# VectorE products and weighings over four value channels in place of two, with one copy DMA for the four, and rank rows made in copies

## Chip, cores and metric

The kernel runs on the 8 cores of one Trainium2 chip. Each core computes 2 of 16 sequences of 128 tokens (256 tokens, 512 features), and the cores exchange nothing. The metric is the device time of the slowest core in microseconds. A group of channels is called by its number, 0 to 15.

## What is computed

Two blocks in a row. The first is a recurrent block (32 heads of 16 channels) with a gated normalization and a channel mixer; the second has two cross attentions and a feed-forward layer. The change lies in the first:

```python
xxx = jnp.tanh((xa + sx * maa_x) @ maa_w1).reshape(b, l, 5, DM)      # DM = 32
xxx = jnp.einsum('blfd,fde->blfe', xxx, maa_w2)
xm = xa[:, :, None] + sx[:, :, None] * (maa_stack + xxx)
xk, xw, xv, xr, xg = (xm[:, :, j] for j in range(5))
w = jnp.exp(-jnp.exp(time_decay + jnp.tanh(xw @ td_w1) @ td_w2))     # td_w1: E x 64
r, k, v = xr @ Wr.T, xk @ Wk.T, xv @ Wv.T                            # by heads
...
def step(s, rkvw):
    a = k_t[..., :, None] * v_t[..., None, :]
    out = jnp.einsum('bhi,bhij->bhj', r_t, u * a + s)
    s = a + w_t[..., :, None] * s
```

The state s of a head is 16 key channels by 16 value channels.

## The kernel before

All tensors stand with features in the 128 partitions (C = 4 chunks of 8 heads) and the 256 tokens along a row. Five programs, one per engine, are written by hand and are kept apart by semaphores; each engine runs its own in the order written.

**Ahead of the recurrence.** TensorE averages for the norm, makes the first keys and values of the attention as filler, then the low-rank products: `mix1` (line 1038) makes 128 rows for four of the mixes and 32 rows for the gate's mix, ScalarE takes tanh, and `mix_products` (line 946, its products at lines 956 and 959) multiplies with `mix2` (four groups of 32 rows, taken by two mixes in turn) and `mix2g` (32 rows). The decay goes through `td1` (line 1053, 64 rows out) and `td2` (line 1059, 64 rows in), and ScalarE makes two exponentials of it (lines 697 and 699). Then the projections V, K and R follow (line 934), and of G the first chunk (line 1004). The constants `mix1`, `mix2`, `mix2g`, `td1` and `td2` are loaded by SP (line 623) among the first weights.

**The recurrence.** A state row is one value channel j of a head over time: s_j(t) = w(t) s_j(t-1) + k(t) v_j(t), scanned by VectorE. A partition holds a key channel, so the values of a head have to be in all 16 partitions of the head. V is stored to `v_home` in HBM (line 635), and SP copies two value channels of a chunk at a time into all partitions (`repeat_values`, line 599; its DMA is line 607), which `v_rep`, a ring of four buffers, takes. The 64 value rows of the kernel (4 chunks by 16) go in pairs p = 0 to 31 and groups of four u = 0 to 15. For a pair VectorE multiplies keys and copied values (`inflow_pair`, line 789), scans two rows (`scan_pair`, line 799) and multiplies by r (`weigh_pair`, line 807). In the loop at line 866 the product of pair p, the scans of p - 1 and the weighing of p - 2 follow each other. Two pairs run ahead; between them stand r u k (line 858) for TensorE (line 1066) and its use (line 864). `inflow` and `states` have two buffers of four rows each; GpSimd sets the first column of `inflow` from the state (line 654). TensorE reads a group of four out once it is weighed (line 1085, its position is set by `READ_LAG` = 4 pairs) between filler products of keys and values (`RECUR_PRODUCTS`).

**SP's order.** A copy waits until the product four pairs earlier is done. Behind every second pair from p = 3 stands one 512 KB load of weights (`LOAD_BESIDE`), which shares SP's queue and the DMA engines.

**After it** come the group norm, the output projection, the channel mixer and the attention. They use TensorE, and the change does not touch them.

Of the kernel before, what the change touches and what calls it, by code (L numbers as in the profile page):

```python
# [8 lines left out]
ALU = mybir.AluOpType  # L9
# [49 lines left out]
REP_RING = 4  # L59
# [413 lines left out]
def recurrent_programs(nc, s, psum, sb, early_sb, sem, ins, v_home):  # L473
# [46 lines left out]
    th, th_g, tw = spare[:, 0:N], spare[0:DM, N:2 * N], spare[0:DD, 2 * N:3 * N]  # L520
# [26 lines left out]
    v_repeated = [sem(f"v_repeated{i}") for i in range(REP_RING)]  # L547
# [51 lines left out]
    def repeat_values(sp, p):  # L599

        c, q = divmod(p, PC)
# [4 lines left out]
        rows = v_home[c, :, :].rearrange("(h j) t -> h (j t)", j=RS)[:, 2 * q * N:2 * q * N + 2 * N]  # L606
        sp.dma_start(v_rep[p % REP_RING][:, :, :].rearrange("p j t -> p (j t)"),
                     rows.unsqueeze(1).broadcast_to([CH, RS, 2 * N])).then_inc(v_repeated[p % REP_RING], 16)
# [36 lines left out]
    def gpsimd(pool):  # L645
# [4 lines left out]
        for u in range(NU):  # L650
            c, q = divmod(u, NJ)
            if u >= 2:
                pool.wait_ge(scanned, (u - 1) * 2)
            nc.gpsimd.tensor_copy(inflow[u % 2][:, :, :, 0], state0[:, c, q * JQ:q * JQ + JQ, :]).then_inc(first_set, 1)

    def scalar(act):
        def read_out(c):
            act.wait_ge(read_mm, PC * (c + 1))
# [29 lines left out]
        nc.scalar.activation(th_g, BB[1][0:DM, :], ACT.Tanh).then_inc(rank_tanh, 1)  # L688
        s.key_out(act, 2)
        act.wait_ge(td_mm, 1)  # L690
        nc.scalar.activation(tw, BB[0][0:DD, :], ACT.Tanh).then_inc(td_tanh, 1)
# [84 lines left out]
    def vector(dve):  # L776
# [8 lines left out]
        def inflow_pair(p):  # L785
            c = p // PC
            dve.wait_ge(first_set, p // 2 + 1)
            dve.wait_ge(v_repeated[p % REP_RING], 16 * (p // REP_RING + 1))
            nc.vector.tensor_tensor(pair_of(inflow, p)[:, :, :, 1:L],
                                    seqs(k_t, c)[:, :, 0:L - 1].unsqueeze(1).broadcast_to([P, 2, GB, L - 1]),  # L790
                                    v_rep[p % REP_RING][:, :, :].rearrange("p j (b t) -> p j b t", b=GB)[:, :, :, 0:L - 1], ALU.mult
                                    ).then_inc(inflow_ready, 1)

        def scan_pair(p):
            dve.wait_ge(inflow_ready, p + 1)
            if p >= RECUR_RING:
                dve.wait_ge(read_mm, p - RECUR_RING + 1)
            for j in range(2):
                scan = nc.vector.tensor_tensor_scan(pair_of(states, p)[:, j, :],
                                                    decay[:, p // PC, :, :].rearrange("p b t -> p (b t)"),  # L800
                                                    pair_of(inflow, p)[:, j, :, :].rearrange("p b t -> p (b t)"), 0.0,
# [3 lines left out]
        def weigh_pair(p):  # L805
            dve.wait_ge(scanned, p + 1)
            nc.vector.tensor_tensor(pair_of(states, p), pair_of(states, p), both(r_t[:, p // PC, :]), ALU.mult
                                    ).then_inc(weighted, 1)

# [41 lines left out]
        for p in range(AHEAD):  # L851
            inflow_pair(p)
        for p in range(AHEAD):
            scan_pair(p)
# [5 lines left out]
        for p in range(AHEAD):  # L860
            weigh_pair(p)
# [4 lines left out]
        for p in range(AHEAD, NP + 2):  # L866
            if p < NP:
                inflow_pair(p)
# [54 lines left out]
    def tensor(pe):  # L923
# [22 lines left out]
        def mix_products(*some):  # L946

            for c in range(C):
                for n in some:
# [8 lines left out]
                    else:  # L958
                        mm = nc.tensor.matmul(MIX_B[n][c], mix2g[:, c * P:c * P + P], th_g, start=True, stop=True)
# [74 lines left out]
        for done, dst, cols in ((0, BB[0], slice(0, P)), (1, BB[1][0:DM, :], slice(P, 5 * DM))):  # L1034
# [9 lines left out]
        for n, f in enumerate(MIXES):  # L1044
# [4 lines left out]
            if f == MIX_W:  # L1049
                head_part(s.early_value, 2, 0)  # L1050
                pe.wait_ge(mixed, 1)
                for c in range(C):
                    mm = nc.tensor.matmul(BB[0][0:DD, :], td1[:, c, :], m[n % 2][:, c, :], start=c == 0, stop=c == C - 1)
# [4 lines left out]
                for c in range(C):  # L1058
                    nc.tensor.matmul(BB[c], td2[:, c * P:c * P + P], tw, start=True, stop=True).then_inc(td_mm, 1)
# [11 lines left out]
        for p in range(NP + READ_LAG):  # L1071
            for n in range(RECUR_PRODUCTS[p], RECUR_PRODUCTS[p + 1]):
                early_product(n)
            if p >= READ_LAG and (p - READ_LAG) % 2:
# [5 lines left out]
                pe.wait_ge(weighted, p - READ_LAG + 1)  # L1080
# [3 lines left out]
                for b in range(JQ):  # L1084
                    mm = nc.tensor.matmul(READ_B[c % 2][b * QUAD:b * QUAD + QUAD, :], sel_r[:, q, :],
                                          pair_of(states, p - READ_LAG - 1 + b // 2)[:, b % 2, :],
                                          start=q == 0, stop=q == NJ - 1)
                mm.then_inc(read_mm, 2)
# [587 lines left out]
```

## Time and profile before

| | |
|---|---|
| Time, median of 3 runs | 449.58 us (448.34, 449.58, 497.2) |
| Profiled execution | 450.49 us |
| Its span, slowest core (core 5) | 448.7 us |
| Spans of all cores | 444.4 to 448.7 us |
| Busy: PE, weight load, DVE, ACT, POOL | 423.0, 371.1, 290.1, 213.6, 16.0 us |
| Mean granted clock of TensorE, core 5 | 0.977 |

PE is TensorE, DVE VectorE, ACT ScalarE, POOL GpSimd; SPq is SP's queue of DMA issues. The span is the time from the first to the last instruction of the core; 1.8 us lie around it in the profiled execution. The recurrence lies from 51 to 145 us. A duration is from an instruction's start to the end of its last write, so the next of the same engine can start before it: where instructions follow each other, starts are compared. In the chain of waits a line is a piece of the chain of work that ended last.

### The profile page before, as it was taken

What the parts mean: (1) busy time and instruction counts of PE and PEld (TensorE: products, weight loads), DVE (VectorE), ACT (ScalarE), POOL (GpSimd) and SP (SyncE); (2) the same over time, 40 slices, a digit from 0 to 9 for tenths busy, and PEclk for the clock granted to TensorE, in tenths of its full rate; (3) what the DMA queues carried; (4) which work ended last, traced back from release to release, by engine and by line L of the source; (5) the groups of instructions that cost most, each with busy time, mean ns of one, the idle gap of its engine ahead of it and who ended that gap; (6) DMA issues with size and microseconds to landing.
All of it is one profiled execution on the core that took longest, in us unless ns stands there. A gap on an engine that the chain in (4) does not pass through costs nothing.

```text
span 448.7 us, 7375 instructions; the slowest of 8 cores (444.4 to 448.7 us)
## 1 busy us (share of the span) xinstructions
PE 423.0 (94%) x2776; PEld 371.1 (83%) x2776; DVE 290.1 (65%) x559; ACT 213.6 (48%) x518; POOL 16.0 (4%) x22
## 2 busy tenths in 40 slices
PE   6999999999986999999999999898999999989996
PEld 5867887775664788888899999796998999869995
DVE  3633287999997548345667766676677665465552
ACT  1514221222231625505767666656676674466651
POOL 0000001332110000000000000000000000000000
PEclk8989998999999999899999999999999999999999
DMA  7999566667775021123055336350353456305301
GB/s 184 340 324 311 168 184 182 203 209 217 214 211 163 9 86 48 50 91 95 0 144 181 101 121 201 113 176 3 106 178 95 107 176 175 109 4 182 95 1 48
DMA packets 20946, 62.88 MB, mean 140 GB/s; under 512 B 2352, under 2 KB 3504, under 8 KB 20912
## 3 DMA queue, kind: packets, MB, share of 16 engines
q1 hardware_dynamic: 20912, 62.42, 45.7%
q8 instruction: 23, 0.38, 0.4%
q14 instruction: 11, 0.09, 0.1%
HBM read 61.36 MB, written 1.05 MB: 139 GB/s over the span
## 4 chain that ended last, share of the span: by engine, by line
PE 73%; DVE 11%; DMA 8%; ACT 5%; issue 2%; SPq 0%; DVEq 0%; ACTq 0%
PE psum L1436 15%; PE psum L1382 13%; PE psum L934 11%; DMA r_v_rep<-v_home 6%; PE psum L434 5%; PE psum L450 4%; PE psum L1399 3%; PE psum L1418 3%; PE psum L403 3%; PE psum L419 3%; PE psum L943 2%; PE psum L1004 2%; DVE w_lo L335 2%; ACT w_hi L329 1%; PE psum L1484 1%
## 5 line engine op out<-in xcount | busy, mean ns | idle before, releaser
L335 DVE TENSOR_TENSOR w_lo<-raw,w_hi 128x1024 fp32r<-128x1024 f32 x60 | 72.6, 1219 | 5.8 <-ACT w_hi L329 3.4
L329 ACT ACTIVATE w_hi<-raw 128x1024 fp32r<-128x1024 f32 x60 | 62.3, 1055 | 0.0
L1382 PE MATMUL psum<-a_h_hi,w_hi 128*128 128x256 f32 x192 | 57.5, 299 | 1.9 <-DVE a_h_lo L339 1.3
L1436 PE MATMUL psum<-a_c_hi,w_hi 128*128 128x256 f32 x192 | 54.5, 284 | 3.9 <-DVE a_c_lo L339 2.5
L1436 PE MATMUL psum<-a_c_hi,w_lo 128*128 128x256 f32 x192 | 54.0, 281 | 0.0
L1382 PE MATMUL psum<-a_h_lo,w_hi 128*128 128x256 f32 x192 | 53.9, 281 | 0.0
L1382 PE MATMUL psum<-a_h_hi,w_lo 128*128 128x256 f32 x192 | 53.9, 281 | 0.0
L1436 PE MATMUL psum<-a_c_lo,w_hi 128*128 128x256 f32 x192 | 53.9, 281 | 0.0
L434 PE MATMUL psum<-r_ctx,whole 128*128 128x256 f32 x160 | 41.5, 393 | 0.0
L1436 PEld LDWEIGHTS psum<-a_c_hi,w_hi 128*128 128x128 f32 x192 | 36.4, 189 | 5.1 <-issue 3.8
L450 PE MATMUL psum<-raw,r_ctx 128*128 128x256 f32 x160 | 40.2, 387 | 0.0
L1382 PEld LDWEIGHTS psum<-a_h_hi,w_hi 128*128 128x128 f32 x192 | 36.4, 189 | 4.3 <-DVE a_h_lo L339 2.5
L434 PEld LDWEIGHTS psum<-r_ctx,whole 128*128 128x128 f32 x160 | 29.9, 193 | 8.8 <-issue 5.1
L1382 PEld LDWEIGHTS psum<-a_h_lo,w_hi 128*128 128x128 f32 x192 | 36.4, 190 | 0.0
L1436 PEld LDWEIGHTS psum<-a_c_lo,w_hi 128*128 128x128 f32 x192 | 36.4, 189 | 0.0
L1436 PEld LDWEIGHTS psum<-a_c_hi,w_lo 128*128 128x128 f32 x192 | 36.3, 189 | 0.0
L1382 PEld LDWEIGHTS psum<-a_h_hi,w_lo 128*128 128x128 f32 x192 | 36.3, 189 | 0.0
L450 PEld LDWEIGHTS psum<-raw,r_ctx 128*128 128x128 f32 x160 | 28.8, 192 | 5.9 <-issue 2.5
L376 ACT ACTIVATE k<-psum,k_bias 128x256 f32<-128x256 f32 x32 | 15.1, 471 | 34.3 <-PE psum L434 33.1
L1218 ACT ACTIVATE a_c_hi<-psum,cols 128x256 fp32r<-128x256 f32 x32 | 15.2, 475 | 22.7 <-PE psum L1418 22.7
L1285 DVE TENSOR_REDUCE a_row_max<-psum 128x2 f32<-128x256 f32 x32 | 13.5, 423 | 18.4 <-PE psum L1399 18.4
L1204 ACT ACTIVATE a_prob<-psum,a_neg_max 128x128 f32<-128x128 f32 x64 | 22.8, 363 | 5.2 <-DVE a_neg_max L1289 5.1
(174 smaller groups left out, 848.9 us busy)
## 6 DMA issues: line engine op xcount, KB each, us to landing
raw<-in_weights SPq DMA_DIRECT2D x78, 512.0 KB, 3.8
whole<-in_weights SPq DMA_DIRECT2D x18, 512.0 KB, 11.0
r_v_rep<-v_home SPq DMA_DIRECT2D x32, 256.0 KB
x<-in_x SPq DMA_DIRECT2D x1, 512.0 KB, 5.5
r_ctx<-in_ctx SPq DMA_DIRECT2D x1, 512.0 KB, 6.9
v_home<-r_gate SPq DMA_DIRECT2D x4, 128.0 KB
out<-x SPq DMA_DIRECT2D x2, 256.0 KB, 2.1
r_mix<-in_mix SPq DMA_DIRECT2D x1, 320.0 KB, 8.8
```

Of the source, the lines that this page charges most:

```text
L329: nc.scalar.activation(w_high[slot][:, :], raw[slot][:, :], ACT.Copy).then_inc(w_hi, 1)
L335: nc.vector.tensor_tensor(w_low[slot][:, :], raw[slot][:, :], w_high[slot][:, :].bitcast(F32), ALU.subtract).then_inc(w_lo, 1)
L376: nc.scalar.activation(k_s[u][:, :], K_B, ACT.Identity, bias=k_bias[:, u:u + 1]).then_inc(k_out, 1)
L403: mm = nc.tensor.matmul(K_B, wp[a][:, off + c * P:off + c * P + P], kv[b][:, c, :], start=c == 0 and i == 0, stop=c == C - 1 and i == len( ...
L434: mm = nc.tensor.matmul(K_B, early(unit)[:, off:off + P], ctx[:, c, :], start=c == 0, stop=c == C - 1)
L450: mm = nc.tensor.matmul(V_B, ctx[:, c, s * L:s * L + L], early(unit)[:, c * 2 * K:c * 2 * K + 2 * K], start=False, stop=c == C - 1)
L934: mm = nc.tensor.matmul(banks[c], s.early(unit)[:, off:off + P], inputs[n][:, kc, :], start=kc == 0, stop=kc == C - 1)
L1204: nc.scalar.activation(prob[b2][:, b, :], S_B[:, b * L:b * L + L], ACT.Exp, scale=SCALE, bias=neg_max[b2][:, b:b + 1], accum_out=row_sum[b ...
L1218: nc.scalar.activation(c_s[g % 2][0][:, :], CTX_B, ACT.Identity, bias=v_gone[:, g:g + 1]).then_inc(c_hi, 1)
L1285: nc.vector.tensor_reduce(row_max[b2][:, :], S_B.rearrange("p (s t) -> p s t", s=GB), AX_X, ALU.max).then_inc(max_ready, 1)
L1382: mm = nc.tensor.matmul(dst, wp[a][:, off + c * P:off + c * P + P], src[b][:, c, :], start=c == 0 and i == 0, stop=c == C - 1 and i == len ...
L1436: mm = nc.tensor.matmul(out_bank(c), wp[a][:, PIECE + c * P:PIECE + c * P + P], src[b][:, :], start=False, stop=last and c % 2 == 1 and i ...
```

## The change

`inflow_quad`, `scan_quad` and `weigh_quad` take four value channels at a time. VectorE's order becomes: products of group u + 1 behind the scans of group u, then the weighing of group u. `v_rep` has two buffers of four channels, and a copy of four channels is one DMA of 512 KB; it waits for the product two groups earlier. The semaphores count groups. The four constants of the two rank products hold copies: `td1` makes its 64 rows twice, `td2` stands twice, the second part of `mix1` makes the gate's 32 rows four times and `mix2g` stands four times; the two products that use them take another copy's rows for each next matmul (`rows`), and the gate's chunks run in the order 0, 2, 1, 3. A rank product of a group of rows is the same as before.

```diff
-REP_RING = 4
@@
-                          (("r_mix1", [P, C, 5 * DM]), ("r_td1", [P, C, DD]), ("r_td2", [DD, E]))]
-    v_rep = [early_sb(f"v_rep{i}", [P, 2, N]) for i in range(REP_RING)]
+                          (("r_mix1", [P, C, 2 * P]), ("r_td1", [P, C, 2 * DD]), ("r_td2", [P, E]))]
+    v_rep = [early_sb(f"v_rep{i}", [P, JQ, N]) for i in range(2)]
-    mix2g = early_sb("mix2g", [DM, E])
+    mix2g = early_sb("mix2g", [P, E])
@@
-        if p >= REP_RING:
-            sp.wait_ge(inflow_ready, p - REP_RING + 1)
+        c, q = divmod(u, NJ)
+        if u >= 2:
+            sp.wait_ge(inflow_ready, u - 1)
@@
-                     rows.unsqueeze(1).broadcast_to([CH, RS, 2 * N])).then_inc(v_repeated[p % REP_RING], 16)
+                     rows.unsqueeze(1).broadcast_to([CH, RS, JQ * N])).then_inc(v_repeated[u % 2], 16)
@@
         for p in range(NP):
-            repeat_values(sp, p)
+            if p % 2 == 0:
+                repeat_values(sp, p // 2)
@@
+        def inflow_quad(u):
+            c = u // NJ
+            dve.wait_ge(first_set, u + 1)
+            dve.wait_ge(v_repeated[u % 2], 16 * (u // 2 + 1))
+            nc.vector.tensor_tensor(inflow[u % 2][:, :, :, 1:L],
+                                    seqs(k_t, c)[:, :, 0:L - 1].unsqueeze(1).broadcast_to([P, JQ, GB, L - 1]),
+                                    v_rep[u % 2][:, :, :].rearrange("p j (b t) -> p j b t", b=GB)[:, :, :, 0:L - 1],
+                                    ALU.mult).then_inc(inflow_ready, 1)
+        def scan_quad(u):
+            dve.wait_ge(inflow_ready, u + 1)
+            if u >= 2:
+                dve.wait_ge(read_mm, u - 1)
...
+        def weigh_quad(u):
+            dve.wait_ge(scanned, u + 1)
+            nc.vector.tensor_tensor(states[u % 2][:, :, :], states[u % 2][:, :, :],
+                                    r_t[:, u // NJ, :].unsqueeze(1).broadcast_to([P, JQ, N]), ALU.mult
@@
-        for p in range(AHEAD, NP + 2):
-            if p < NP:
-                inflow_pair(p)
-            if AHEAD <= p - 1 < NP:
-                scan_pair(p - 1)
-            if p - 2 >= AHEAD:
-                weigh_pair(p - 2)
+        inflow_quad(1)
+        for u in range(1, NU):
+            scan_quad(u)
+            if u + 1 < NU:
+                inflow_quad(u + 1)
+            weigh_quad(u)
@@
-            for c in range(C):
+            for c in (range(C) if some != (4,) else (0, 2, 1, 3)):
@@
-                        mm = nc.tensor.matmul(MIX_B[n][c], mix2g[:, c * P:c * P + P], th_g, start=True, stop=True)
+                        rows = slice(c // 2 * DM, c // 2 * DM + DM)
+                        mm = nc.tensor.matmul(MIX_B[n][c], mix2g[rows, c * P:c * P + P], th_g[rows, :], start=True,
+                                              stop=True)
@@
-                    nc.tensor.matmul(BB[c], td2[:, c * P:c * P + P], tw, start=True, stop=True).then_inc(td_mm, 1)
+                    rows = slice(c % 2 * DD, c % 2 * DD + DD)
+                    nc.tensor.matmul(BB[c], td2[rows, c * P:c * P + P], tw[rows, :], start=True, stop=True
+                                     ).then_inc(td_mm, 1)
@@
-        "mix1": r("maa_w1").reshape(C, P, 5 * DM).transpose(1, 0, 2),
+        "mix1": np.concatenate([maa_w1[:, :, :P]] + [maa_w1[:, :, P:]] * 4, 2),
-        "mix2g": r("maa_w2")[4],
-        "td1": r("td_w1").reshape(C, P, DD).transpose(1, 0, 2),
-        "td2": r("td_w2"),
+        "mix2g": np.concatenate([r("maa_w2")[4]] * 4),
+        "td1": np.concatenate([td_w1] * 2, 2),
+        "td2": np.concatenate([r("td_w2")] * 2),
```

VectorE in the recurrence, before, from the use of r u k (line 864) on: L789 is the product, L799 a scan, L807 the weighing; `r_sx` and `r_m1` are the two state buffers (a scan is printed as SCALAR_TENSOR_TENSOR).

```order
L864 TENSOR_TENSOR r_og<-psum,r_gate 128x256 x4
L789 TENSOR_TENSOR r_inflow1<-r_k_t,r_v_rep2 128x4x127
L789 TENSOR_TENSOR r_inflow1<-r_k_t,r_v_rep3 128x4x127
L799 SCALAR_TENSOR_TENSOR r_m1<-r_decay,r_inflow1 128x256 x2
L789 TENSOR_TENSOR r_inflow0<-r_k_t,r_v_rep0 128x4x127
L799 SCALAR_TENSOR_TENSOR r_m1<-r_decay,r_inflow1 128x256 x2
L807 TENSOR_TENSOR r_m1<-r_m1,r_r_t 128x512
L789 TENSOR_TENSOR r_inflow0<-r_k_t,r_v_rep1 128x4x127
L799 SCALAR_TENSOR_TENSOR r_sx<-r_decay,r_inflow0 128x256 x2
L807 TENSOR_TENSOR r_m1<-r_m1,r_r_t 128x512
```

The same place now:

```order
L863 TENSOR_TENSOR r_og<-psum,r_gate 128x256 x4
L789 TENSOR_TENSOR r_inflow1<-r_k_t,r_v_rep1 128x8x127
L799 SCALAR_TENSOR_TENSOR r_m1<-r_decay,r_inflow1 128x256 x4
L789 TENSOR_TENSOR r_inflow0<-r_k_t,r_v_rep0 128x8x127
L807 TENSOR_TENSOR r_m1<-r_m1,r_r_t 128x1024
L799 SCALAR_TENSOR_TENSOR r_sx<-r_decay,r_inflow0 128x256 x4
```

The scans of group 2 (into `r_sx`) stand behind one narrow weighing of group 1 before, and behind its whole weighing now.

SP at the start of the recurrence, before, from the store of the values on: `r_v_rep` rows are the copies, `whole` and `raw` rows weight loads.

```order
L635 DMA v_home<-r_gate 4x32x256 x4
L607 DMA r_v_rep0<-v_home 128x1x512
L607 DMA r_v_rep1<-v_home 128x1x512
L607 DMA r_v_rep2<-v_home 128x1x512
L607 DMA r_v_rep3<-v_home 128x1x512
L309 DMA whole2<-in_weights 128x1024
```

The same place now:

```order
L634 DMA v_home<-r_gate 4x32x256 x4
L606 DMA r_v_rep0<-v_home 128x1x1024
L606 DMA r_v_rep1<-v_home 128x1x1024
L308 DMA whole2<-in_weights 128x1024
L606 DMA r_v_rep0<-v_home 128x1x1024
L308 DMA raw2<-in_weights 128x1024
```

The loads keep their places between the groups; each copy is one row of twice the length.

## Rows read from the trace of the kernel before

**Rows 1.** Chain of waits, core 5, 0 to 200 us: start, length, what.

```profile
36.23 2.03 PE psum L1059 x8
38.26 1.93 PE psum L956 x16
...
47.29 1.92 PE psum L959 x8
...
65.49 2.10 PE psum L1066 x8
...
74.95 0.67 PE psum L1085 x8
...
101.88 8.95 DMA r_v_rep<-v_home
...
129.24 10.35 DMA r_v_rep<-v_home
...
143.32 1.19 DVE r_m L807 x2
144.52 0.04 issue
144.56 0.68 PE psum L1085 x8
```

**Rows 2.** VectorE in order of time: start, length, line, what, count, idle before it and releaser.

```profile
60.70 0.69 DVE L789 TENSOR_TENSOR r_inflow<-r_k_t,r_v_rep 128x508 f32<-128x508 f32 x1 [0.83 <-DMA r_v_rep<-v_home]
61.30 2.43 DVE L799 TENSOR_TENSOR_SCAN r_sx<-r_decay,r_inflow 128x256 f32<-128x256 f32 x4
63.65 1.65 DVE L858 SCALAR_TENSOR_TENSOR r_m<-r_r_t,r_vec,r_k_t 128x256 f32<-128x256 f32 x4
...
75.75 1.27 DVE L799 TENSOR_TENSOR_SCAN r_sx<-r_decay,r_inflow 128x256 f32<-128x256 f32 x2 [2.04 <-PE psum L1085]
...
98.20 0.68 DVE L807 TENSOR_TENSOR r_sx<-r_sx,r_r_t 128x512 f32<-128x512 f32 x1
98.79 0.69 DVE L789 TENSOR_TENSOR r_inflow<-r_k_t,r_v_rep 128x508 f32<-128x508 f32 x1
99.38 1.28 DVE L799 TENSOR_TENSOR_SCAN r_m<-r_decay,r_inflow 128x256 f32<-128x256 f32 x2
100.57 0.68 DVE L807 TENSOR_TENSOR r_sx<-r_sx,r_r_t 128x512 f32<-128x512 f32 x1
...
139.68 0.69 DVE L789 TENSOR_TENSOR r_inflow<-r_k_t,r_v_rep 128x508 f32<-128x508 f32 x1 [1.57 <-DMA r_v_rep<-v_home]
...
181.62 1.22 DVE L343 TENSOR_TENSOR kv_lo<-r_ctx,kv_hi 128x1024 fp32r<-128x1024 f32 x1
182.75 1.22 DVE L335 TENSOR_TENSOR w_lo<-raw,w_hi 128x1024 fp32r<-128x1024 f32 x1
```

**Rows 3.** SP's queue in order of time, same columns: store, first copies, four later pairs.

```profile
46.50 2.43 SPq L635 DMA_DIRECT2D v_home<-r_gate  x4
51.52 3.42 SPq L607 DMA_DIRECT2D r_v_rep<-v_home  x4
...
78.23 2.95 SPq L607 DMA_DIRECT2D r_v_rep<-v_home  x2
...
82.96 2.95 SPq L607 DMA_DIRECT2D r_v_rep<-v_home  x2
...
101.88 2.97 SPq L607 DMA_DIRECT2D r_v_rep<-v_home  x2
...
126.88 2.94 SPq L607 DMA_DIRECT2D r_v_rep<-v_home  x2
```

**Rows 4.** Windows, core 5: length, busy PE, PEld, DVE, ACT, POOL; clock, DMA share, GB/s.

```profile
10.00:30.00 20.00, 20.00 (x89) 15.18 (x87) 8.44 (x19) 7.71 (x18) 0.00 (x0) 0.87 1.01 337
...
75.00:110.00 35.00, 34.68 (x195) 24.69 (x192) 34.25 (x58) 7.33 (x18) 10.85 (x7) 0.99 0.70 211
```

**Rows 5.** Cores: span and mean granted clock.

```profile
core 5: 448.7 us, clock 0.977
core 6: 444.6 us, clock 0.980
```

More of the change, by code:

```diff
@@ L546, in recurrent_programs @@
     v_stored = [sem(f"v_stored{i}") for i in range(C)]
-    v_repeated = [sem(f"v_repeated{i}") for i in range(REP_RING)]
+    v_repeated = [sem(f"v_repeated{i}") for i in range(2)]
     zero_ready, zeroed, warm_ready = sem("zero_ready"), sem("zeroed"), sem("warm_ready")
@@ L597, in both, with repeat_values @@
         return t.unsqueeze(1).broadcast_to([P, 2, N])
-    def repeat_values(sp, p):
-        c, q = divmod(p, PC)
-        if p >= REP_RING:
-            sp.wait_ge(inflow_ready, p - REP_RING + 1)
+    def repeat_values(sp, u):
+        c, q = divmod(u, NJ)
+        if u >= 2:
+            sp.wait_ge(inflow_ready, u - 1)
         if q == 0:
             sp.wait_ge(v_stored[c], 16)
-        rows = v_home[c, :, :].rearrange("(h j) t -> h (j t)", j=RS)[:, 2 * q * N:2 * q * N + 2 * N]
-        sp.dma_start(v_rep[p % REP_RING][:, :, :].rearrange("p j t -> p (j t)"),
-                     rows.unsqueeze(1).broadcast_to([CH, RS, 2 * N])).then_inc(v_repeated[p % REP_RING], 16)
+        rows = v_home[c, :, :].rearrange("(h j) t -> h (j t)", j=RS)[:, JQ * q * N:JQ * q * N + JQ * N]
+        sp.dma_start(v_rep[u % 2][:, :, :].rearrange("p j t -> p (j t)"),
+                     rows.unsqueeze(1).broadcast_to([CH, RS, JQ * N])).then_inc(v_repeated[u % 2], 16)
     def sync(sp):
@@ L652, in gpsimd @@
             if u >= 2:
-                pool.wait_ge(scanned, (u - 1) * 2)
+                pool.wait_ge(scanned, u - 1)
             nc.gpsimd.tensor_copy(inflow[u % 2][:, :, :, 0], state0[:, c, q * JQ:q * JQ + JQ, :]).then_inc(first_set, 1)
@@ L657, in read_out @@
         def read_out(c):
-            act.wait_ge(read_mm, PC * (c + 1))
+            act.wait_ge(read_mm, NJ * (c + 1))
             nc.scalar.activation(og[:, c, :], READ_B[c % 2], ACT.Copy).then_inc(og_ready, 1)
@@ L687, in scalar @@
         act.wait_ge(rank_mm, 2)
-        nc.scalar.activation(th_g, BB[1][0:DM, :], ACT.Tanh).then_inc(rank_tanh, 1)
+        nc.scalar.activation(th_g, BB[1], ACT.Tanh).then_inc(rank_tanh, 1)
         s.key_out(act, 2)
         act.wait_ge(td_mm, 1)
-        nc.scalar.activation(tw, BB[0][0:DD, :], ACT.Tanh).then_inc(td_tanh, 1)
+        nc.scalar.activation(tw, BB[0], ACT.Tanh).then_inc(td_tanh, 1)
         s.early_value_out(act, 2)
@@ L783, in blend @@
                                                   in1=src[:, c, :, 1:L + 1], op0=ALU.mult, op1=ALU.add)
[L785 to L801, printed above, removed]
+        def inflow_quad(u):
[6 more added lines that the diff above has]
+                                    ALU.mult).then_inc(inflow_ready, 1)
@@ L802, in scan_pair @@
+        def scan_quad(u):
+            dve.wait_ge(inflow_ready, u + 1)
+            if u >= 2:
+                dve.wait_ge(read_mm, u - 1)
+            for j in range(JQ):
+                scan = nc.vector.tensor_tensor_scan(states[u % 2][:, j, :],
+                                                    decay[:, u // NJ, :, :].rearrange("p b t -> p (b t)"),
+                                                    inflow[u % 2][:, j, :, :].rearrange("p b t -> p (b t)"), 0.0,
                                                     ALU.mult, ALU.add)
@@ L850, in vector @@
         dve.wait_ge(proj_out, 3 * C)
-        for p in range(AHEAD):
-            inflow_pair(p)
-        for p in range(AHEAD):
-            scan_pair(p)
+        inflow_quad(0)
+        scan_quad(0)
         dve.wait_ge(proj_mm, 3 * C)
@@ L859, in vector @@
                                            op0=ALU.mult, op1=ALU.mult).then_inc(ruk_ready, 1)
-        for p in range(AHEAD):
-            weigh_pair(p)
+        weigh_quad(0)
         for c in range(C):
@@ L1033, in tensor @@
         pe.wait_ge(t_dev, 1)
-        for done, dst, cols in ((0, BB[0], slice(0, P)), (1, BB[1][0:DM, :], slice(P, 5 * DM))):
+        for done, dst, cols in ((0, BB[0], slice(0, P)), (1, BB[1], slice(P, 2 * P))):
             for c in range(C):
@@ L1052, in tensor @@
                 for c in range(C):
-                    mm = nc.tensor.matmul(BB[0][0:DD, :], td1[:, c, :], m[n % 2][:, c, :], start=c == 0, stop=c == C - 1)
+                    mm = nc.tensor.matmul(BB[0], td1[:, c, :], m[n % 2][:, c, :], start=c == 0, stop=c == C - 1)
                 mm.then_inc(td_mm, 1)
@@ L1079, in tensor @@
                     pe.wait_ge(og_ready, c - 1)
-                pe.wait_ge(weighted, p - READ_LAG + 1)
+                pe.wait_ge(weighted, (p - READ_LAG) // 2 + 1)
                 if q == 1:
```

12 lines of the change are left out of this document (5 added, 7 removed).

## The prediction, made before the changed kernel ran

> **What bounds the kernel now.** I read the chain of waits first, then the queues of VectorE and of SP in order of time, then two windows. The chain for the first 200 us is TensorE without a gap until read-out 0 (line 1085, 74.95 us), then the recurrence: VectorE rows in turn with transfers that copy value rows into every partition, 8.95 us and 10.35 us in the two pieces shown, until VectorE's last weighing at 143.32 us lets TensorE read the last four channels at 144.56 [rows 1]. After that TensorE carries the chain, and nothing there depends on this change, so the span moves by as much as the end of the last weighing, 144.51 us (143.32 + 1.19). To see why VectorE is late, look at its queue [rows 2]: between 98.20 and 100.57 us one pair of channels takes 2.37 us, with no gap: weighing 98.20 to 98.79 (0.59 from start to start), inflow product 98.79 to 99.38 (0.59), two scans 99.38 to 100.57 (1.19). Four channels cost 4.73 us (2 x 2.365). Its gaps name two others: 2.04 us for TensorE's read-out 0 before the scans of group 2 (75.75 us; groups of four channels are counted 0 to 15), and waits for the value copies, 0.83 us at group 0 and 1.57 us at the last pair (139.68). So VectorE sets the pace with the transfers close behind. SP's queue shows how close [rows 3]: the copies of a group go out 4.73 us after those before (78.23, 82.96) while VectorE alone paces, but from 101.88 to 126.88 us five groups take 25.00 us, 5.00 each. There the copies pace.
>
> **The merged VectorE operations.** Removed are 16 inflow products and 16 weighings out of 32 and 32; the 64 scans stay. A 1024-element subtraction of two fp32 tensors takes 1.13 us to the next one's start (181.62 to 182.75) [rows 2]; two of 512 take 2 x 0.59 = 1.18. I take 1.13 for the wide weighing and 1.12 for the wide product (1016 elements), so a group costs 1.12 + 4 x 0.59 + 1.13 = 4.61 us in place of 4.73: 0.12 us less. From group 2's scans to the end there are 14 groups of scans, 14 weighings and 13 products: 14 x 2.36 + 14 x 1.13 + 13 x 1.12 = 63.4 us. Before, that stretch held the same scans, 29 narrow weighings and 26 narrow products (14 x 2.36 + 55 x 0.59 = 65.5 us) and its waits made it 144.51 - 75.75 = 68.76 us. One narrow weighing less stands in it because the new order weighs all of group 1 ahead of the wait for read-out 0. Two places have an operation directly behind the one that feeds it (group 0, last weighing): 0.1 us each, the difference between the wide row's 1.22 us duration and its 1.13 us pitch. The sum without waits for copies is 63.6 us.
> The Trainium skill (VectorE: DVE Perf Modes, section "The TRN2 errata — SBUF-src ops pay a fixed extra latency per instruction") says that each instruction pays a fixed term, and gives (N+151)/0.96 ns for an fp32 two-tensor operation. An estimate by that page is 0.157 us per merge, so the 27 merges of this stretch would give 4.2 us. The trace's starts lie closer than its durations, so the row decides: 0.05 or 0.06 us per merge.
>
> **The copies.** One transfer of 512 KB takes the place of two of 256 KB; the bytes are the same. It goes out when the product two groups earlier ends, and all of it must land before the next use: 2 x 4.61 - 1.12 = 8.1 us, where each half had 4 x 2.365 - 0.59 = 8.9. A copy is never seen at 512 KB. Bounds: if the pieces cost by bytes, the pace of a late group stays at 5.00 us, the last copy lands where it did (139.6) and the gain is nothing: the tail behind the last copy even grows, from 4.8 us (139.68 to 144.51) to 1.12 + 1.13 + 2.36 + 0.1 + 1.13 = 5.8, since the weighing of group 14 now stands behind the product of group 15, and the end is 145.4. If half as many, twice as long pieces bring the pace under 4.61 us, no copy is waited for. The weight loads are pieces of 4 KB: at 10 to 30 us they move 337 GB/s at a DMA share of 1.01, while copies (2 KB pieces) and loads together move 211 GB/s at 0.70, which is 301 GB/s at a full share [rows 4]. Pieces of 2 KB are thus some 10% dearer. Over 78.23 to 126.88 us ten groups took 4.87 us each; with half the bytes being copies I take 4.75 for the new pace. Group 2's scans start at 76.4 us (next part), so group 3's product at 78.8, and group 15's twelve groups later at 135.8; of the 1.57 us by which the last copy was late I leave 0.4, and with the tail of 5.8 us the last weighing ends at 142.0.
>
> **The start.** Two terms oppose each other. TensorE: two products with 64 and 32 rows get their rows on alternate row groups. Eight rows of line 1059 take 2.03 us and eight of line 959 1.92, 0.25 each; sixteen of line 956, which already alternate, take 1.93, or 0.12 each [rows 1]. At that rate both save 1.0 us; I leave out 0.5 of it for ScalarE's exponentials, which stand between the first of them and the next projection: 1.5 us earlier at line 1066. The wider first products have as many instructions and columns: nothing. DMA: the constants grow by 640 KB (192 + 192 + 128 + 128). The queue is full from the start (share 1.01), and at 337 GB/s this is 1.9 us for all behind it; the store of values, issued at 46.50, comes through at 51.5, when the first copy goes out [rows 3]. I take 1.5 us later for group 0, product at 62.2 instead of 60.70. Scans end at 62.2 + 1.12 + 0.1 + 2.36 = 65.8, where line 858 started at 63.65. TensorE wants its first product at 65.49 and could have had it at 64.0; with 0.41 us for the first of line 858's four it gets it at 66.2, 0.7 late. The bounds are 1.5 us early (copies on time) and 2 us late. Read-out 0 moves with it, from 75.62 (74.95 + 0.67) to 76.3, and the 2.04 us gap takes up VectorE's part. With 63.6 us behind it the end would be 140.0 if no copy were late and 145.4 if the copies kept their pace: I take the 142.0 above.
>
> **The sum.** 144.5 - 142.0 = 2.5 us. The profiled execution took 450.49 us, span 448.7 and 1.8 around it: 448.0. The median of the runs, 449.58, lies 0.9 under it: 447.1 us. Other cores, such as core 6 with 444.6 us against core 5 with 448.7 [rows 5], have an earlier end already; the slowest counts.
>
> **Rivals.**
> The copies hold their pace. For it: from 101.88 us on VectorE waits for them and their time to landing is 9 to 10 us though the DMA share is only 0.70, so some of the sixteen engines are full while others idle. Against it: larger pieces. Then the end is the 145.4 us of the bound above, and the time 449.6 + 0.9 = 450.5.
> By the Trainium skill (DMA: Bandwidth & Descriptors, section "Why a DMA increments its semaphore by 16 and not by 1") a transfer spreads over the largest number of engines up to 16 that divides the slowest dimension of both sides; that is 8 here, before and after, and a group puts 64 KB of copies and 32 KB of loads on each of those. By that rule, at the 337 GB/s of sixteen engines, a group takes 4.67 us, an estimate between the two paces above.
> Slower: group 0 is the place. If the 640 KB delay the first copy by the full 1.9 us, the 512 KB copy needs 1 us more than its first half did, and group 2's copy, released later too, is late for its product by another 1 to 2 us, then the start loses 2 to 3 us with the copies pacing as above: end at 146.5 to 147.5, 452.1 us. It decides from the point where the first product starts after 63.5. Against it: at 78.23 to 82.96 us no copy held VectorE.
> All of it comes: copies under 4.61 us per group and TensorE's 1.5 us kept, read-out 0 done at 74.1 and end at 137.7 to 139: 443.5 us. Against it: one core's worst engine is enough to hold the time.
> That the alternate rows do not run together at 64 rows is possible too; it costs only the 1.5 us of the start, 0.5 us here, as the copy is later anyway.
>
> **How the numbers follow.** Forecast 0.5, copies hold 0.22, slower 0.13, all 0.15. The likeliest's own range is 445.5 to 448.7. For 8 in 10 I go up to 451.0, which takes in the second case and the edge of the third, and down to 444.3. A change of over 2%, about 9 us, the smallest that a measurement of this kernel tells from none, is more than the best case gives and three times what the worst costs: 0.03 faster, 0.94 the same, 0.03 slower.
>
> **What would show it.** Right: wide products and weighings with a pitch of 1.12 and 1.13 us; 4.61 us per group; eight rows of the two rank products in 1.0 us; the first product at 62, read-out 0 near 76; gaps before products of 1 to 2 us in all; end at 142. Wrong: copies issued 4.9 us or more apart (the second case), a first product past 63.5 (the third), or a last weighing under 139.5 (the fourth). The forecast is wrong altogether if the span and the end of the last weighing do not move together.

## The result, and the profile after

The changed kernel took 462.28 us (median of 5 runs, 455.37 to 496.56) against 449.58 us before (5 runs, 447.32 to 497.2): a ratio of 1.0208, 95% interval [1.013, 1.0287]. The ratio goes by the fast runs alone, of the changed kernel 455.37 and 460.87 us, and leaves out the one near 497 us, where half of the cores had a granted clock near 0.82, and those of 462.28 (the profiled one) and 463.95 us, which were over 1.5% above the fastest at the usual clock. Measured again (e9), the ratio was 1.0139 [1.0091, 1.0187]. So it is slower, and whether by 2% the intervals leave open; 447.1 us was forecast.

The profiled execution took 462.28 us, span 460.4 us. The cores [rows 5] now lie far apart at like clocks:

```profile
core 3: 458.7 us, clock 0.980
...
core 5: 444.0 us, clock 0.984
core 6: 460.4 us, clock 0.980
```

Before, the cores stood within 4.3 us; now 16.4 us lie between core 5, which is faster than any core before, and core 6. Which core is last changes from run to run. The chain of waits of core 6 answers to [rows 1]:

```profile
39.03 5.82 PE psum L932 x26
45.35 9.96 DMA v_home<-r_gate
55.32 9.38 DMA r_v_rep<-v_home
...
74.74 8.93 DMA r_v_rep<-v_home
83.76 1.23 DVE r_inflow L789
85.00 10.92 DMA r_v_rep<-v_home
96.02 1.23 DVE r_inflow L789
97.26 8.52 DMA r_v_rep<-v_home
...
140.37 11.31 DMA r_v_rep<-v_home
...
156.51 1.24 DVE r_m L807
157.79 0.68 PE psum L1087 x8
```

From 45 us to the end of the recurrence the chain is a copy, the product that takes it, the next copy that this product releases, and so on. VectorE's scans, which stood between the copies before, are hardly in it. The last weighing ends at 157.75 us (156.51 + 1.24); 142.0 was forecast. Behind it lie 302.6 us (460.4 - 157.75), where 304.2 lay before (448.7 - 144.5). So the whole loss stands ahead of that point, and the chain there is copies. VectorE there, answering to [rows 2]:

```profile
64.83 1.22 DVE L789 TENSOR_TENSOR r_inflow<-r_k_t,r_v_rep 128x1016 f32<-128x1016 f32 x1 [7.57 <-DMA r_v_rep<-v_home]
...
79.96 2.44 DVE L799 TENSOR_TENSOR_SCAN r_sx<-r_decay,r_inflow 128x256 f32<-128x256 f32 x4 [0.54 <-PE psum L1087]
...
105.87 1.22 DVE L789 TENSOR_TENSOR r_inflow<-r_k_t,r_v_rep 128x1016 f32<-128x1016 f32 x1
107.01 1.22 DVE L807 TENSOR_TENSOR r_sx<-r_sx,r_r_t 128x1024 f32<-128x1024 f32 x1
108.14 2.43 DVE L799 TENSOR_TENSOR_SCAN r_m<-r_decay,r_inflow 128x256 f32<-128x256 f32 x4
111.41 1.22 DVE L789 TENSOR_TENSOR r_inflow<-r_k_t,r_v_rep 128x1016 f32<-128x1016 f32 x1 [0.83 <-DMA r_v_rep<-v_home]
112.54 1.22 DVE L807 TENSOR_TENSOR r_m<-r_m,r_r_t 128x1024 f32<-128x1024 f32 x1
113.67 2.43 DVE L799 TENSOR_TENSOR_SCAN r_sx<-r_decay,r_inflow 128x256 f32<-128x256 f32 x4
116.84 1.22 DVE L789 TENSOR_TENSOR r_inflow<-r_k_t,r_v_rep 128x1016 f32<-128x1016 f32 x1 [0.73 <-DMA r_v_rep<-v_home]
```

The operations do what they should: product to weighing 1.14 us, weighing to scans 1.13 us. But 12 of the 16 products wait for their copy, 20.1 us in all, 7.6 of it at group 0. SP's queue [rows 3] shows the copies themselves, and two windows [rows 4] what the DMA engines move, in core 6 and then in core 5 of the same execution, which hardly waits:

```profile
85.00 0.59 SPq L606 DMA_DIRECT2D r_v_rep<-v_home  x1
...
91.77 0.59 SPq L606 DMA_DIRECT2D r_v_rep<-v_home  x1
...
112.65 0.59 SPq L606 DMA_DIRECT2D r_v_rep<-v_home  x1
...
118.08 0.59 SPq L606 DMA_DIRECT2D r_v_rep<-v_home  x1
```

```profile
75.00:110.00 35.00, 31.76 (x181) 23.40 (x180) 29.78 (x40) 6.83 (x17) 2.10 (x6) 1.00 0.70 181
...
75.00:110.00 35.00, 35.00 (x201) 25.49 (x201) 33.92 (x45) 7.71 (x19) 11.76 (x8) 1.00 0.71 220
```

The copies shown go out 6.77 and 5.43 us apart (4.73 to 5.00 before). At the DMA share of 0.70 at which the engines moved 211 GB/s before, those of core 6 move 181. Those of core 5 move 220 at 0.71 with the same copies, so the form of the copy alone does not set the rate; what else differs between the cores, no run shows. TensorE's rank products are as forecast, eight matmuls in 1.06 and 1.07 us (to the next line's start, 37.03 and 47.13):

```profile
35.97 1.14 PE L1060 MATMUL psum<-r_xc,r_td 64*128 64x256 f32 x8
...
46.06 1.13 PE L958 MATMUL psum<-r_xc,r_mix2g 32*128 32x256 f32 x8
```

### The profile page after: what moved, and what is told of

Read it like the earlier page. It is cut to its first block, busy times and chain, and to the rows that moved or that the text cites. A ratio compares the mean times of both kernels' runs of the same rounds, so it can differ in the third digit from the quotient of the medians.

```text
span 460.4 us, 7297 instructions; the slowest of 8 cores (444.0 to 460.4 us)
## 1 busy us (share of the span) xinstructions
PE 418.3 (91%) x2776; PEld 369.2 (80%) x2776; DVE 289.0 (63%) x527; ACT 213.6 (46%) x518; POOL 5.0 (1%) x22
## 4 chain that ended last, share of the span: by engine, by line
PE 60%; DMA 21%; DVE 11%; ACT 5%; issue 2%; SPq 0%; DVEq 0%; ACTq 0%
DMA r_v_rep<-v_home 17%; PE psum L1438 14%; PE psum L1384 12%; PE psum L932 7%; PE psum L1401 3%; PE psum L1420 3%; PE psum L433 3%; PE psum L402 3%; PE psum L418 2%; DMA v_home<-r_gate 2%; DVE r_inflow L789 2%; PE psum L449 2%; PE psum L941 2%; DVE w_lo L334 2%; DMA x<-in_x 1%
## 5 line engine op out<-in xcount | busy, mean ns | idle before, releaser
L789 DVE TENSOR_TENSOR r_inflow<-r_k_t,r_v_rep 128x1016 f32<-128x1016 f32 x16 | 19.4, 1215 | 20.6 <-DMA r_v_rep<-v_home 20.1
L1220 ACT ACTIVATE a_c_hi<-psum,cols 128x256 fp32r<-128x256 f32 x32 | 15.2, 475 | 22.7 <-PE psum L1420 22.7
```

The source lines that it names most:

```text
L789: nc.vector.tensor_tensor(inflow[u % 2][:, :, :, 1:L], seqs(k_t, c)[:, :, 0:L - 1].unsqueeze(1).broadcast_to([P, JQ, GB, L - 1]), v_rep[u ...
L1220: nc.scalar.activation(c_s[g % 2][0][:, :], CTX_B, ACT.Identity, bias=v_gone[:, g:g + 1]).then_inc(c_hi, 1)
```

## The experiments

Theories: **release** (a buffer of four channels is given back only by the product two groups earlier, too late for a copy of 8 to 11 us), **transfer** (one copy of 512 KB in pieces of 4 KB is carried more slowly than two of 256 KB in pieces of 2 KB), and **start** (the larger constants delay the first copy). The table reads each profiled execution by cores: the pace is the start of group 15's product less that of group 4's, over 11; the waits are VectorE's idle times ahead of the products behind group 0, summed. Of e9 the profiled execution, 467.77 us, is the longest of five (the shortest took 459.41).

| run | copies of a group, buffers | VectorE | pace, us | waits, us | first product, us | ratio |
|---|---|---|---|---|---|---|
| before | 2 x 256 KB, two groups | pairs | 4.73-4.96 | 0.0-2.6 | 57.0-59.6 | 1 |
| changed | 512 KB, two | fours | 4.66-5.66 | 0.8-13.0 | 61.3-64.8 | 1.0208 |
| e1 | as before | pairs | 4.74-5.10 | 0.5-3.8 | 57.8-59.5 | 0.9949 [0.9903, 0.9994] |
| e2 | 512 KB, two | fours | 4.79-5.65 | 3.2-13.4 | 59.2-63.1 | 1.0164 [1.0108, 1.0221] |
| e3 | row halves, two | fours | 4.65-5.26 | 0.8-9.3 | 59.4-63.3 | 1.0103 [1.0062, 1.0144] |
| e4 | 512 KB, two | pairs | 5.49-5.92 | 8.5-15.2 | 59.0-63.5 | 1.0263 [1.0186, 1.0339] |
| e9 | as changed | fours | 4.85-6.16 | 3.6-21.8 | 61.3-63.2 | 1.0139 [1.0091, 1.0187] |
| e10 | 512 KB, three | fours | 4.66-5.37 | 1.8-8.7 | 60.6-63.9 | 1.0 [0.9943, 1.0057] |
| e11 | as changed, small loads | fours | 4.79-4.90 | 1.9-3.8 | 60.9-63.7 | 0.9936 [0.9891, 0.998] |
| e12 | 2 x 256 KB, three | pairs | 4.73-4.96 | 0.0-1.8 | 58.4-59.7 | 0.987 [0.9843, 0.9898] |
| e13 | row halves, three | fours | 4.59-4.86 | 0.0-2.5 | 59.4-61.4 | 0.9894 [0.9834, 0.9954] |
| e14 | even and odd, three | fours | 4.59-4.83 | 0.0-2.0 | 60.7-62.6 | 0.9874 [0.9802, 0.9946] |
| e15 | 512 KB, three | fours | 4.59-5.48 | 0.0-8.6 | 61.7-64.4 | 1.0101 [1.0027, 1.0176] |
| e16 | 2 x 256 KB, three | pairs | 4.73-5.00 | 0.0-2.4 | 58.1-60.4 | 0.9912 [0.986, 0.9963] |
| e17 | even and odd, two | fours | 4.61-4.98 | 0.6-4.1 | 60.1-62.9 | see below |
| e18 | head halves, three | fours | 6.88-7.42 | 28.7-34.9 | 61.5-64.4 | see below |

A group stands for two pairs. e1 to e4, e9 to e12 and e13 to e16 shared a chip each; e5 to e8 come below.

**e1, e2: the two parts alone.** e1 is the kernel before with the changed constants and rank products only; e2 is the changed kernel with them taken out again:

```diff
-                          (("r_mix1", [P, C, 2 * P]), ("r_td1", [P, C, 2 * DD]), ("r_td2", [P, E]))]
+                          (("r_mix1", [P, C, 5 * DM]), ("r_td1", [P, C, DD]), ("r_td2", [DD, E]))]
```

> The kernel before with the rank copies alone (640 KB more constants, rows on alternate row groups); VectorE and the value copies as before. If the constants delay the value store and so the whole recurrence: first product about 2 us later than before, last weighing 2 us later, 451 to 453 us. If TensorE's saving of 1.5 us counts and the delay is absorbed: 448 to 449.5 us.

> The changed kernel with the rank products as before: wide VectorE operations and 512 KB copies, without the 640 KB. If the 512 KB copies are what costs (pace over 5 us per group on the worst core): 453 to 456 us. If the loss came from the late start alone: 446 to 448 us, groups at 4.61 to 4.8 us.

The rank rows alone are 0.5% faster, the rest alone 1.6% slower; the profiled execution of e2 is like its median (462.40 and 462.45 us) and has the waits of the changed kernel. The start theory falls as a cause by itself: with the larger constants the first product stands where it stood, though the copies are released later (52.58 us in core 5 of e1, 51.52 before [rows 3]).

**e3, e4: the copies and VectorE's width apart.** e3 is e2 with each group copied by two transfers of 256 KB, one for each pair of rows, both released by the one product two groups earlier. e4 is the kernel before, VectorE in pairs, with copies of 512 KB that wait for both pairs of the group two earlier:

```diff
+        half = p % 2 * 2
+        sp.dma_start(v_rep[p // 2 % 2][:, half:half + 2, :].rearrange("p j t -> p (j t)"),
@@ e4
+        if u >= 2:
+            sp.wait_ge(inflow_ready, 2 * u - 2)
```

> As e2_wide_only, but each group's values come by two DMAs of 256 KB (2 KB pieces), both let go by the same product two groups earlier. If the 4 KB pieces are what makes the copies slow: pace back under 5 us, 445 to 448 us. If it is the release by groups (all of a group's bytes let go at once, none earlier): as slow as e2_wide_only, 453 to 456 us.

> The kernel before with 512 KB copies alone: VectorE stays with two channels, a copy of four channels waits for both products of two groups earlier. If the copies cost, by pieces or by release: 453 to 457 us and products waiting 5 us or more in all on the worst core. If only the combination with wide operations costs: within 1 us of 449.6.

e4, without a wide operation, has the largest ratio (its interval overlaps that of e2): every core goes 5.49 us or more and waits 8.5 us or more for copies. So the merged copies, with the release that belongs to them, are the loss, not VectorE's width. Its release is later still than that of e2: a copy of e4 goes out behind the second pair of a group and is needed for the first, which leaves 3 x 2.365 - 0.59 = 6.5 us by the rows of before, where e2 leaves 8.1. e3 has shorter waits than e2, but its interval overlaps that of e2, and waits of up to 9.3 us remain: with two buffers, cutting the transfer by rows did not mend the loss. Release and transfer are not told apart.

**e5 to e8: a chip with a lower clock.** Against the changed kernel, e5 has a third buffer, e6 puts 1 KB between the 4 KB rows of `v_home`, e7 brings an eighth of the loads beside and behind the copies (seven eighths of these weights are left out, and so what it computes is not the kernel's result), e8 has e3's copies:

```diff
+    v_rep = [early_sb(f"v_rep{i}", [P, JQ, N]) for i in range(3)]
@@ e6
+        rows = v_home[c, :, 0:JQ * N].rearrange("(h q) t -> h q t", q=NJ)[:, q, :]
@@ e7
+        some = slice(0, UNIT // 8 if n >= PACED else UNIT)
```

> The changed kernel with a third buffer for the copies, so each copy goes out one group (4.6 us) earlier. If the late release is what costs (two buffers hold too little for 8 to 10 us from issue to landing): groups at 4.61 to 4.7 us on all cores, 1.5% or more faster than the changed kernel and no slower than the one before. If the engines that carry the copies are full: the pace of the worst core stays at 5.5 us after the first groups and the time within 1% of the changed kernel's.

> The changed kernel with 1 KB of padding behind each 4 KB row of the value store, so that the rows of neighbouring heads lie 20 KB apart instead of 16. If equal spacing makes the reads of a copy collide in HBM: worst pace under 5 us and 1% or more faster than the changed kernel. If not: the same as the changed kernel, within 0.5%.

> The changed kernel, in which the early weight loads beside and behind the copies bring an eighth of their bytes (seven eighths of these weights are left as they were). If loads and copies share full engines: pace 4.61 us, hardly a wait, the last weighing near 140 to 142 us, 1.5 to 2.5% faster than the changed kernel. If the copies alone cannot keep up, or the release is too late: pace stays over 5 us.

> The changed kernel with two DMAs of 256 KB per group in place of one of 512 KB, both let go as the one was. From the parts measured alone (rank copies 0.5% faster, wide operations with two DMAs 1.0% slower than before): 0.5% slower than before if they add up, and 1.0 to 1.5% faster than the changed kernel.

The ratios, 1.0475, 1.0506, 1.0446 and 1.0443, are not told from one another and compare unlike clocks: they stand on 444.77 and 448.11 us of the kernel before, with every core near full clock, while eight of its other nine runs there, with some cores near 0.93, took 463.12 to 466.53 us. Here TensorE set the pace. Core 6 of e5, two windows, columns as in [rows 4]:

```profile
60.00:78.00 18.00, 12.73 (x46) 10.39 (x45) 13.57 (x21) 2.46 (x8) 1.48 (x2) 0.79 0.72 167
80.00:120.00 40.00, 40.00 (x194) 27.92 (x192) 36.53 (x48) 7.73 (x19) 7.92 (x8) 0.81 0.71 205
```

TensorE is busy throughout the second window at a granted clock of 0.81, and all eight cores of e5 go 5.17 us per group. Of these runs only waits can be read: at most 0.3 us with three buffers, 1.2 with small loads, but up to 8.8 with padded rows and 9.7 with row halves. Padding does not cure it. At this slower pace the earlier release did away with the waits (e5), and two transfers with the changed kernel's release did not (e8).

**e9 to e12: the changed kernel, a third buffer, small loads, six pair buffers.** e10 and e11 are e5 and e7 again, e11 with the same weights left out; e12 is e1 with

```diff
-REP_RING = 4
+REP_RING = 6
```

> The changed kernel once more, beside the next three on one chip. In the call before, the granted clock of TensorE stayed at 0.81 through the recurrence in the experiments and TensorE then set its pace, so the times of that call compare badly. Both theories expect here what was measured first: ratio 1.01 to 1.03, groups 4.7 to 5.7 us apart (from the product of group 4 to that of group 15, by core), waits for copies of 1 to 13 us in all by core, first product 61 to 65 us.

> A third 512 KB buffer again, beside the changed kernel. Release theory (a copy may go out only when the product two groups earlier has ended, 8.1 us before its use, and it takes 8 to 11 us): with a third buffer a copy has 8.1 + 4.6 = 12.7 us, the waits fall under 1.5 us on every core, groups stand 4.6 to 4.75 us apart unless TensorE's clock is down, and the time falls to a ratio of 0.985 to 1.0. Throughput theory (the engines that carry the copies can't bring a group in less than 5.0 us on the worst core): the waits are only put off by one group, the groups from 4 to 15 stay 5.0 us or more apart on the worst cores, ratio 1.01 or more.

> The weight loads that go out beside or behind the copies bring only an eighth of their bytes (the rest of those weights is left out), two buffers as in the changed kernel. Throughput theory: the engines that carry the copies are relieved of a third of their bytes, latency falls to 6 to 7 us, waits under 1.5 us, groups 4.6 to 4.75 us apart. Release theory: the latency falls too where loads were what lengthened it, so the same is allowed; if the waits stay at 4 us or more on several cores, the loads are not the cause, and the copies alone take 8 us or more.

> The kernel before with the copied rank rows and with a ring of six 256 KB buffers in place of four; VectorE still forms and weighs pairs. Release theory: a copy has 8.9 + 4.7 = 13.6 us, no waits for copies behind group 1, 4.73 us per group, ratio 0.985 to 0.995 (the ring of four gave 0.995 with 0.5 to 3.8 us of such waits). Throughput theory: as with the ring of four, 4.75 to 5.1 us per group, ratio 0.995. If it comes out level with the changed kernel with three buffers, the four-wide operations are worth nothing measurable; the rows of VectorE give them 0.12 us per group, 1.6 us in all, ratio 0.004.

The third buffer wins 1.4% on this chip, so late release is part of it. But five cores still wait 5 us or more, so it is not all: the release theory's 1.5 us was missed, and so was the throughput theory's ratio of 1.01, though its 5.0 us or more on the worst cores came. The products of core 5 of e10 and of core 0 of e12, 76 to 150 us (count, busy, mean ns, idle before them):

```profile
L789 DVE TENSOR_TENSOR r_inflow<-r_k_t,r_v_rep 128x1016 f32<-128x1016 f32 x13 | 15.8, 1215 | 8.7 <-DMA r_v_rep<-v_home 8.2 <-POOL r_inflow L654 0.2
```

```profile
L789 DVE TENSOR_TENSOR r_inflow<-r_k_t,r_v_rep 128x508 f32<-128x508 f32 x26 | 17.6, 679 | 0.1
```

At a depth of three groups and the same bytes, pairs of 256 KB go with waits of 0.7 us or less on seven of eight cores, and transfers of 512 KB wait 1.8 to 8.7 us. (A pair's copy has 13.6 us there and a group's 12.7, so the release is not quite the same.) The weight loads slow the copies: cut to an eighth, they leave 4.79 to 4.90 us per group even with two buffers. Its waits, 1.9 to 3.8 us, are above the 1.5 expected, and by its expectation both theories allow this, so it does not choose between them.

**e13 to e16: piece length, transfer size, release.** All four have a depth of three groups. e13 gives the changed kernel two transfers of 256 KB by row halves (pieces of 2 KB); e14 two of 256 KB to even and to odd partitions (pieces of 4 KB); e15 is e10 and e16 is e12 again. The copy of e14:

```diff
+        for i in range(2):
+            sp.dma_start(v_rep[u % 3][i::2, :, :].rearrange("p j t -> p (j t)"),
+                         rows.unsqueeze(1).broadcast_to([CH, RS // 2, JQ * N])).then_inc(v_repeated[u % 3], 16)
```

> The changed kernel with a third buffer of 512 KB, each group filled by two transfers of 256 KB (pieces of 2 KB) in place of one of 512 KB (pieces of 4 KB); a buffer is given back by one product, as with three buffers. Piece theory (a copy in 4 KB pieces costs the engines more per byte than in 2 KB pieces: 255 ns a piece in the run with small loads, against 2 x 104 ns in the kernel before): waits under 1 us on nearly every core, groups 4.6 to 4.7 us apart, and 2 us less than pairs with six buffers (12 x 0.12 and more): ratio 0.98 to 0.99. Release theory (two 256 KB buffers given back together come too late): waits as with three 512 KB buffers, 2 to 9 us, ratio 1.0.

> Three buffers, and each group filled by two transfers of 256 KB that both have pieces of 4 KB (the even partitions, then the odd ones). It has the piece length of the changed kernel and the transfer size of the one before. Piece theory: like three 512 KB buffers, waits of 2 to 9 us by core and 4.7 to 5.4 us per group, ratio 1.0. If it is the size of one transfer that counts and not its pieces: like the run with six pair copies, waits under 1 us, 4.6 to 4.7 us per group, ratio 0.98 to 0.99.

> Three 512 KB buffers once more, beside the two above and on their chip: ratio 0.995 to 1.005, waits 2 to 9 us by core, 4.7 to 5.4 us per group, latency of a copy 11 to 16 us.

> The kernel before with copied rank rows and six 256 KB buffers, once more: ratio 0.985 to 0.99. Against the first run of this call it tells what VectorE's four-wide operations are worth: by its rows 0.12 us per group, 1.6 us, 0.004 of the time, if the copies come at the same pace in both.

The piece theory falls: with pieces of 4 KB e14 has no wait on seven of eight cores, and nothing shows its copies to be slower. The loads queued behind the copies tell of them, 80 to 120 us, core 5 of e15 and then of e14, neither waiting (KB, median us from issue to landing):

```profile
r_v_rep<-v_home SPq DMA_DIRECT2D x8, 512.0 KB
raw<-in_weights SPq DMA_DIRECT2D x5, 512.0 KB, 10.8
whole<-in_weights SPq DMA_DIRECT2D x3, 512.0 KB, 11.2
```

```profile
r_v_rep<-v_home SPq DMA_DIRECT2D x17, 256.0 KB
raw<-in_weights SPq DMA_DIRECT2D x6, 512.0 KB, 8.4
whole<-in_weights SPq DMA_DIRECT2D x3, 512.0 KB, 8.2
```

By cores the medians of the `raw` loads are 10.8 to 15.9 us in e15, 7.6 to 13.3 in e14 and 10.0 to 13.6 in e13.

Late release falls as the sole cause too: e13, e14 and e15 release alike, and only e15, with the single transfer, has waits of 6 to 8.6 us (three cores) and a ratio above 1. With three buffers, what is left is the single transfer of 512 KB; with two, e3 shows that cutting it by rows is not enough. Both count. The ratio of e15, 1.0101, lies outside the 0.995 to 1.005 expected after e10, so what a third buffer alone wins may differ from chip to chip; the changed kernel itself did not run on this one. e13, e14 and e16 overlap: at a free-running pace VectorE's wide operations, 4.59 against 4.73 us per group, are not told apart in the time.

**e17, e18: two buffers, and another cut.** e17 is the changed kernel, two buffers, with e14's copy and nothing else. e18 has three buffers and halves by heads:

```diff
+            heads = slice(i * CH // 2, i * CH // 2 + CH // 2)
+            sp.dma_start(v_rep[u % 3][i * P // 2:i * P // 2 + P // 2, :, :].rearrange("p j t -> p (j t)"),
+                         rows[heads].unsqueeze(1).broadcast_to([CH // 2, RS, JQ * N])).then_inc(v_repeated[u % 3], 16)
```

> The changed kernel with its two buffers; only the copy of a group goes out as two transfers of 256 KB with pieces of 4 KB, to the even and to the odd partitions, in place of one of 512 KB. With three buffers this brought the latency of a group from 10 to 16 us down to 7 to 8 us on seven of eight cores. If the single large transfer is the cause of the loss, then even with the release two groups earlier (8.1 us) the waits fall under 2 us on most cores, 4.6 to 4.75 us per group, ratio 0.985 to 0.995. If the late release is needed for the loss to be mended, the waits stay at 3 us or more on several cores and the ratio is 1.0 or above.

> Three buffers, and each group filled by two transfers of 256 KB with pieces of 4 KB, now to partitions 0 to 63 (four heads) and 64 to 127 (the other four) in place of even and odd ones. If only the size of one transfer counts: like the even and odd halves, waits under 1 us on nearly every core, 4.6 us per group, latency 7 to 8 us, ratio 0.985 to 0.99. If the spread of each transfer over all eight heads and every second partition is what helped: latencies of 11 us or more and waits of 2 to 9 us, ratio 1.0 or more.

On this chip cores 0 to 3 ran at a granted clock near 0.93 in every run, of the kernel before too (466.04 to 491.57 us), so there is no ratio. e17 took 464.43 to 468.38 us. Of cores 4 to 7 the slowest took 448.5 us in e17 (mean of 9 runs) and 448.7 before (of 6; in a seventh these cores were at 0.89): level. Its waits, 0.6 to 4.1 us, are a third of those that the changed kernel had (it did not run on this chip), and the pace is 4.61 to 4.98. So this cut took away most of the waits even with two buffers. That it is the size of the transfer is not shown by this, as e3, cut by rows and on another chip, kept waits of up to 9.3 us. The first theory of its expectation holds for four of eight cores (waits under 2 us), and its forecast ratio can't be read.

e18 broke both of its forecasts, for a reason of its own. Core 5, columns as above:

```profile
80.00:120.00 40.00, 33.17 (x160) 23.42 (x159) 25.50 (x34) 6.09 (x15) 1.18 (x6) 0.87 0.44 144
```

The DMA share falls to 0.44 while VectorE waits 31.1 us: most of the engines' time goes unused, and yet the copies are late. The Trainium skill (DMA: Bandwidth & Descriptors, section "Why a DMA increments its semaphore by 16 and not by 1") has a transfer use the largest number of engines up to 16 that divides the slowest dimension of both sides, the lowest-numbered ones. By that rule four heads use four engines, the same in both halves. An estimate by it: 128 KB of copies and 32 KB of loads on each, at the 21 GB/s of one engine (337 / 16, [rows 4]), is 7.8 us; the traces, with 6.88 to 7.42, lie 5 to 12% below it, far from the 4.67 by eight engines. So e18 did not separate whether size or the order of partitions made e14 better.

## Why the prediction was wrong

- **VectorE: right.** Pitches of 1.12 and 1.13 us and a group of 4.61 us were forecast; e14 runs at 4.59 us where nothing waits. The gain is real but has nothing to act on in a recurrence that waits for copies.
- **TensorE: right.** Eight rank matmuls take 1.06 and 1.07 us for 2.03 and 1.92, and e1 is 0.5% faster.
- **The copies: the step that failed.** The pace was taken as 4.75 us per group, between 4.61 and an upper bound of 5.00 "if the pieces cost by bytes". It measured 4.66 to 5.66 by core and 5.57 on the slowest, past the upper bound, and waits of 1 to 2 us in all became 20.1, of which 12.5 behind group 0. Two errors made it. First, 5.00, the pace of the old copies, was no bound for the new ones: one transfer of 512 KB serves worse than two of 256 KB with the same bytes and release (e15 against e13 and e14), which no row of before excluded. The premise that longer pieces are cheaper is not refuted, as e14 and e17 have pieces of 4 KB and short waits, but it did not carry over to them in one transfer. Second, the slack was worked out (8.1 us for 8.9) and then not used in the pace, though copies already took 9 to 10 us; on one chip a third buffer won 1.4%.
- **The start: right in kind, too small.** The first copy was to go out 1.5 us later, 2 at most; it went out at 52.6 to 55.3 us by core, for 50.6 to 51.5, 3.0 us later in the mean (in e1, with the same constants, 1.7). The first product was forecast at 62.2 us and came at 61.3 to 64.8. Half a group no longer suffices for it: in core 6 it is 9.38 us until all 512 KB are there. Pairs hide that (e1, e12); a wide product can't. Group 2's scans start at 79.96 us in core 6, for 76.4: 3.6 of the 15.7 us (157.7 - 142.0) by which its end was missed. The other 12.1 come behind it, where the copies set the pace.
- **The estimate of 4.67 us per group by eight engines,** from the Trainium skill (DMA: Bandwidth & Descriptors, the section named above), was further from the measured 5.57 than the 4.75 of the sum. But it put the copies at the edge of VectorE's 4.61, and e18, which by that rule has half as many engines, is near its estimate.
- **The rivals.** "The copies hold their pace" had the right place, and its sign, copies 4.9 us or more apart, came, but its 450.5 us rests on the 5.00. The slower rival named group 0, the 63.5 us and the copies' pace; on three of eight cores the first product came later than that (64.83 us on core 6), and its price, 452.1 us, was built on the same 5.00.
- **The span follows the end of the last weighing: right,** within 1.6 us: 302.6 us behind it for 304.2.

Open: why a single transfer of 512 KB to all partitions is served worse than two of 256 KB, and why the same copies keep 4.66 us on one core and 5.66 on another of one execution. Pieces and release are ruled out as the sole cause; size against the order in which partitions are written is not settled, nor is what cutting alone, with two buffers, wins in the time.

## What to carry over

Merging transfers was not free here even at equal bytes. Work out what the busiest engines carry per iteration, and where that is close to the pace (4.67 and 4.61 us here), take "slower than now" into the range. A wait for a buffer should be priced as slack against measured latency before anything else is; a third buffer with transfers of 256 KB turned 1.4 to 2% slower into 1.1 to 1.3% faster than before (e13, e14). The kernel with pairs gains as much by the same depth (0.9 to 1.3%, e12 and e16), so the widening itself has shown no gain. When operations are widened, look at what they now wait for as a whole.

## What the runs showed of the hardware

With three buffers, one 512 KB copy per group gave waits of up to 8.6 us and a ratio of 1.0101, two of 256 KB to interleaved partitions 2.0 us and 0.9874; the load queued behind them landed after 10.8 to 15.9 us and 7.6 to 13.3. Halves over four heads: 6.88 to 7.42 us per group and a DMA share of 0.44. And the same kernel went 5.17 us per group on every core of one chip (e5), with TensorE busy throughout at a granted clock of 0.81 (a mean between its levels of 1.2 and 2.4 GHz), and 4.66 to 5.37 on another, at 1.00 (e10). In core 6 of both TensorE had been busy for 12 to 13 of the 18 us before; e10:

```profile
60.00:78.00 18.00, 12.02 (x51) 9.57 (x51) 14.48 (x23) 1.53 (x4) 1.47 (x2) 0.81 0.72 175
80.00:120.00 40.00, 39.65 (x226) 28.50 (x224) 39.36 (x51) 9.11 (x23) 20.22 (x8) 1.00 0.71 228
```
